# A two-layer model with a selective scan: gates and split weights through DRAM, and two VectorE steps moved to other engines

### What does this kernel compute?

```python
proj = hidden_states @ W_in.T
u, gate = jnp.split(proj, 2, axis=-1)
...                                     # u: causal convolution over 4 tokens
u = jax.nn.silu(jnp.transpose(x, (0, 2, 1)) + conv_b)
ssm_p = u @ Wx.T
dt, Bm, Cm = jnp.split(ssm_p, [R, R + N], axis=-1)
...                                     # each of the three is normalised
delta = jax.nn.softplus(dt @ Wdt.T + dt_bias)

def step(state, xs):
    d_t, B_t, C_t, u_t = xs
    dA = jnp.exp(d_t[..., None] * A)
    state = dA * state + (d_t * u_t)[..., None] * B_t[:, None, :]
    y_t = jnp.einsum('bdn,bn->bd', state, C_t)
    return (state, y_t)
...
y = jnp.swapaxes(ys, 0, 1) + u * D_param
y = y * jax.nn.silu(gate)
return y @ W_out.T
```

### What does the change do?

- The end of y: TensorE adds u times D as a ninth step of its sum, with a diagonal matrix that ScalarE makes for each tile; ScalarE then copies the sum from PSUM. VectorE's operation is gone.
- The sum of the two parts of softplus is made by GpSimd, after the third dBu of a tile; ScalarE writes the second part to SBUF for it.
- The projections of units 1 to 3 use three float32r matmuls for one of float32. The split weights, made in the first projection, are stored to DRAM there and loaded in the later ones; the low parts of the activations are made by VectorE.
- The gates, which lay in SBUF for all tiles, go to DRAM and come back tile by tile. This makes the room for the rest.
- The prefetch of the weights of the last stage goes from 6 to 8 half rows. Some semaphores are merged.

```diff
-HALVES = 6
+HALVES = 8
-        sg = sb("l1_sg", [P, DT, BANK])
-        xT = sb("l1_xT", [P, KT, BANK])
+        sg_new = sb("l1_sg_new", [P, 2, BANK])
+        sg_old = sb("l1_sg_old", [P, 2, BANK])
+        xT = sb("l1_xT", [P, 2 * KT, BANK])
...
             def w_u(K, i):
-                sp.dma_start(ring[:, 0, :], slice3(a["w_in"], i)).then_inc(s_winu, 16)
+                sp.dma_start(ws[:, 0, :, :].bitcast(FP), parts_of(i)).then_inc(s_winu, 16)
...
+            def keep_parts(i, slot):
+
+                for part, w in enumerate((wh, wl)):
+                    sp.dma_start(ws_dram[bass.ds(i + DT * slot, 1), :, part, :].rearrange("a p n -> p (a n)"),
+                                 w[:, slot, :].bitcast(FP)).then_inc(s_wst[slot], 16)
+
+            def keep_gate(K, i, par):
+
+                sp.wait_ge(s_sg, K * DT + i + 2)
+                sp.dma_start(slice3(sg_dram, K * DT + i), sg_new[:, par, :]).then_inc(s_sgs[par], 16)
+
+            def gate_load(K, j, par):
+                sp.dma_start(sg_old[:, par, :], slice3(sg_dram, K * DT + j)).then_inc(s_sgl[par], 16)
+
+            def project_0_transfers(i, par, more):
+                for slot in range(2):
+                    sp.wait_ge(s_wl[slot], i + 1)
+                    if more:
+                        w_raw(i + 1, slot)
+                    keep_parts(i, slot)
+                    if slot == 0 and not (isinstance(i, int) and i == 0):
+                        keep_gate(0, i - 1, 1 - par)
...
-                def gated(j, K=K):
+                def gated(j, par, half, K=K):
+
+                    pool.wait_ge(s_sgl[par], (half + (K * (DT // 2) + 1)) * 16)
                     pool.wait_ge(s_yt, K * DT + j + 2)
-                    nc.gpsimd.tensor_tensor(tile(u, j), tile(u, j), tile(sg, j), ALU.mult).then_inc(s_y, 1)
+                    apart(pool, s_apart_pool)
+                    nc.gpsimd.tensor_tensor(tile(u, j), tile(u, j), sg_old[:, par, :], ALU.mult).then_inc(s_y, 1)
...
                         if q == 1 and early >= 1:
-                            gated(j - 1)
+                            gated(j - 1, 1 - par, half - (1 - par))
+                        if q == DELTA_AFTER and last is not True:
+                            pool.wait_ge(s_spl, m + 2)
+                            nc.gpsimd.tensor_tensor(delta[:, 1 - par, :], spl[:], delta[:, 1 - par, :], ALU.add)\
+                                .then_inc(s_delta, 1)
...
-                ins = nc.tensor.matmul(ps[:, bank, :], ring[:, slot, P * k:P * k + P], xT[:, k, :],
-                                       start=(k == 0), stop=(k == KT - 1))
+                for n, (part, x) in enumerate(((0, Th), (0, Tl), (1, Th))):
+                    ins = nc.tensor.matmul(ps[:, bank, :], ws[:, slot, part, P * k:P * k + P], x[:, k, :],
+                                           start=(k == 0 and n == 0), stop=(k == KT - 1 and n == 2))
...
-                                                   start=(at_ == 0 and n == 0), stop=(at_ == 7))
+                                                   start=(at_ == 0 and n == 0), stop=False)
+                        if at_ == 7:
+                            pe.wait_ge(s_diag, m + 1)
+                            ins = nc.tensor.matmul(ps[:, YB, :], diag[:, par, :], tile(u, j), start=False, stop=True)
...
-                    nc.scalar.activation(ps[:, DL, :], spl[:], ACT.Ln, bias=1.0).then_inc(s_spl, 1)
+                    nc.scalar.activation(ps[:, DL, :] if isinstance(j, int) and j == 0 else spl[:], spl[:], ACT.Ln, bias=1.0).then_inc(s_spl, 1)
...
             def high_weights(i, slot):
 
                 act.wait_ge((s_winu, s_wing)[slot], 16 * i + 16)
+                if not (isinstance(i, int) and i == 0):
+                    act.wait_ge(s_wst[slot], 32 * i)
...
+                def skip_weights(j, par):
+                    nc.scalar.activation(diag[:, par, :], ident[:], ACT.Copy, scale=column(j, D_P)).then_inc(s_diag, 1)
+
+                def take_y(j, K=K):
+
+                    act.wait_ge(s_sum, (K * DT + j) * 8 + 16)
+                    apart(act, s_apart_act)
+                    nc.scalar.activation(tile(u, j), ps[:, YB, :], ACT.Copy).then_inc(s_yt, 1)
...
                         if 3 <= n < 7 and not last:
                             softplus(K, j + 1, 1 - par, n - 3)
+                        if n == 1:
+                            skip_weights(j, par)
+                        if n == 3 and early >= 1:
+                            take_y(j - 1)
...
             project_norm(1, 4)
+            low_tiles(8, range(4), Tl, Th, s_Tl)
...
-                        if p == 1 and early >= 1:
-                            finish_y(K, j - 1)
-                        if p == DELTA_AT and not last:
-                            make_delta(K, j + 1, 1 - par)
...
                 for t in range(4):
+                    if t == 2 and K + 2 < UNITS:
+                        low_tiles(x0 - 8, range(4), Tl, Th, s_Tl)
                     if t >= 2:
                         low_tiles(x0, (t - 2,))
```

More of the change, by code:

```diff
@@ L238, in _ @@
         def _(sp_):
-            sp_.wait_ge(s_xi0, 1)
+            sp_.wait_ge(s_index, 1)
             for k in range(ORDER):
@@ L272, in _ @@
         def _(pool):
-            nc.gpsimd.memset(xi[:], HID).then_inc(s_xi0, 1)
+            nc.gpsimd.memset(xi[:], HID).then_inc(s_index, 1)
             identity(nc, pool, ident[:], s_const)
@@ L279, in _ @@
             nc.gpsimd.tensor_copy(iota[:], iota_i[:]).then_inc(s_const, 1)
-            pool.wait_ge(s_idx, 1)
+            pool.wait_ge(s_index, 4)
             def gather(c, tt, k):
@@ L320, in _ @@
             pe.wait_ge(s_const, 2)
-            pe.wait_ge(s_xf, 1)
+            pe.wait_ge(s_index, 2)
             for k in range(ORDER):
                 ins = nc.tensor.transpose(ps[:, 0, 16 * k:16 * k + 16], xf[:, k, :], ident[0:16, 0:16])
-            ins.then_inc(s_ixT, 1)
-            pe.wait_ge(s_idx, 1)
+            ins.then_inc(s_index, 1)
+            pe.wait_ge(s_index, 4)
             def transposes(src, bank, x_done):
@@ L565, in _ @@
                 ins = ts_(xf[:, k, :], xi[:, k, :], float(k * VOC1), None, ALU.add)
-            ins.then_inc(s_xf, 1)
-            dve.wait_ge(s_ixT, 1)
+            ins.then_inc(s_index, 1)
+            dve.wait_ge(s_index, 3)
             nc.vector.tensor_copy(idx[:].rearrange("p g k -> p k g"),
-                                  ps[:, 0, 0:16 * ORDER].rearrange("p (k g) -> p k g", g=16)).then_inc(s_idx, 1)
+                                  ps[:, 0, 0:16 * ORDER].rearrange("p (k g) -> p k g", g=16)).then_inc(s_index, 1)
             dve.wait_ge(s_const, 6)
@@ L736 @@
 CONV_AT = 6
-DELTA_AT = 3
+DELTA_AFTER = 2
 PROJECT_AT = (0, 8, 8, 10, 12, 14, 16, 16, 16)
@@ L748, with layer1 @@
 TURN_AT = 23
-HALVES = 6
-def layer1(nc, a, h_dram, y_dram, wf_dram, out):
+HALVES = 8
+def layer1(nc, a, h_dram, y_dram, sg_dram, ws_dram, wf_dram, out):
     with ExitStack() as ctx:
@@ L783, in layer1 @@
         u = sb("l1_u", [P, DT, BANK])
-        sg = sb("l1_sg", [P, DT, BANK])
-        xT = sb("l1_xT", [P, KT, BANK])
+        sg_new = sb("l1_sg_new", [P, 2, BANK])
+        sg_old = sb("l1_sg_old", [P, 2, BANK])
+        xT_at = -(-nc.sbuf_base // 32) * 32
+        xT = sb("l1_xT", [P, 2 * KT, BANK])
         g_at = -(-nc.sbuf_base // 32) * 32
         g = sb("l1_g", [P, 4, 2, BANK])
-        ring = sb("l1_ring", [P, 2, HID])
+        ring_at = -(-nc.sbuf_base // 32) * 32
+        ring = sb("l1_ring", [P, 4, HID])
         s3 = sb("l1_s3", [P, 4, BANK])
         spl = sb("l1_spl", [P, BANK])
-        up_at = nc.sbuf_base
         up = sb("l1_up", [P, TAPS - 1 + BANK])
         taps = sb("l1_taps", [P, TAPS, P])
+        diag = sb("l1_diag", [P, 2, P])
         stats = sb("l1_stats", [P, 8, 2, 6])
@@ L806, in layer1 @@
         KB = 1024
+        Th = at("Th", 0, [P, KT, BANK], FR, base=xT_at)
+        Tl = at("Tl", 16 * KB, [P, KT, BANK], FR, base=xT_at)
+        ws = at("w_in_parts", 0, [P, 2, 2, HID], FR, base=ring_at)
         rep = at("rep", 0, [P, 2 * NS, BANK])
@@ L838, in layer1 @@
         sums = ps[:, UB:UB + 2, :].rearrange("p h n -> p (h n)")
-        halves = [ring[:, n // 2, BANK * (n % 2):BANK * (n % 2) + BANK] for n in range(4)]
-        halves += [at(f"late_half{n}", n * 2 * KB, [P, BANK], base=up_at)[:] for n in range(HALVES - 4)]
+        halves = [ring[:, n // 2, BANK * (n % 2):BANK * (n % 2) + BANK] for n in range(HALVES)]
         def column(j, n):
@@ L853, in slice3, with parts_of @@
             return t[bass.ds(j, 1), :, :].rearrange("a p n -> p (a n)")
+        def parts_of(j):
+            return ws_dram[bass.ds(j, 1), :, :, :].rearrange("a p s n -> p (a s) n")
         s_const = sem("const")
@@ L872, in layer1 @@
         s_up = sem("up_in")
-        s_edge = sem("edge")
+        s_diag = sem("diag")
         s_conv = sem("conv")
@@ L877, in layer1 @@
         s_sg = sem("sg_s")
+        s_sgs = [sem(f"sg_stored{n}") for n in range(2)]
```

(108 more changed lines are left out.)

9 lines of the change are left out of this document (2 added, 7 removed).

### Where does the old version spend its time?

The page is one execution under the profiler, slowest core; times in us unless marked ns, Lnnn a source line. Parts: engine busy times, 40 slices in busy tenths (PEclk is TensorE's granted clock), DMA queues, the critical chain, the costliest instruction groups (busy, mean ns, idle before and its releaser), DMA issues.

```text
span 3534.4 us, 30197 instructions
## 1 busy us (share of the span) xinstructions
PE 3113.0 (88%) x8668; PEld 1612.7 (46%) x8668; DVE 2568.9 (73%) x2715; ACT 1567.1 (44%) x2778; POOL 1805.7 (51%) x758
## 2 busy tenths in 40 slices
PE   3699999698799999988999999889999978778787
PEld 1344444486344444763444447634444433333275
DVE  2555553343899996459999964599999499999834
ACT  2232331243566664235666642356666343444321
POOL 6133120000688884008888840088888287877600
PEclk9799999899899999988999999889999989899898
DMA  8323410222011112440111124201111134334251
GB/s 221 64 60 84 83 24 24 89 97 88 16 46 46 46 46 84 153 140 25 46 46 43 42 91 152 84 25 46 46 49 47 65 102 132 101 127 138 75 187 71
DMA packets 112289, 278.74 MB, mean 79 GB/s; under 512 B 12678, under 2 KB 28608, under 8 KB 112064
## 3 DMA queue, kind: packets, MB, share of 16 engines
q1 hardware_dynamic: 102976, 244.00, 20.6%
q0 software_dynamic: 9216, 33.56, 4.9%
HBM read 239.76 MB, written 37.75 MB: 79 GB/s over the span
## 4 chain that ended last, share of the span: by engine, by line
PE 33%; DVE 28%; ACT 9%; issue 8%; POOL 1%; ACTq 1%; DVEq 1%; DMA 0%; POOLq 0%; SPq 0%
DVE l_ps L1817 19%; PE l_ps L1369 11%; PE l_ps L1206 11%; DVE l_g L1835 7%; PE l_ps L1342 4%; PE l_ps L1219 3%; PE l_ps L1296 3%; ACT l_ps L1589 2%; ACT L1490 1%; POOL l_dBu L1179 1%; ACT l_s L1444 1%; ACT l_spl L1446 1%; ACT l_taps L1456 1%; PE l_ps L1200 1%; ACT l_u L1490 1%
## 5 line engine op out<-in xcount | busy, mean ns | idle before, releaser
L1179 POOL TENSOR_TENSOR l_dBu<-l_s,l_rep 128x2048 f32<-128x2048 f32 x256 | 1160.4, 4534 | 58.5 <-DVE l_ps L1817 58.1
L1342 PE MATMUL l_ps<-l_g,l_ident 128*128 128x512 f32 x1536 | 790.0, 640 | 171.7 <-DVE l_g L1835 170.0
L1589 ACT ACTIVATE l_ps<-l_s,l_cols 128x512 f32<-128x512 f32 x1024 | 676.6, 683 | 438.2 <-DVE l_g L1835 405.9
L1219 PE MATMUL l_ps<-l_xT,l_ring 128*128 128x512 f32 x1536 | 701.2, 595 | 3.4 <-ACT l_u L1490 3.4
L1835 DVE TENSOR_TENSOR l_g<-l_ps,l_rep 128x1024 f32<-128x1024 f32 x512 | 625.4, 1221 | 27.8
L1817 DVE TENSOR_TENSOR_SCAN l_ps<-l_ps,l_state,l_dBu 128x512 f32<-128x512 f32 x512 | 630.5, 1275 | 4.9 <-ACT l_ps L1589 4.3
L1817 DVE TENSOR_TENSOR_SCAN l_ps<-l_ps,l_dBu 128x512 f32<-128x512 f32 x512 | 598.4, 1214 | 0.2
L1342 PEld LDWEIGHTS l_ps<-l_g,l_ident 128*128 128x128 f32 x1536 | 300.2, 202 | 607.0 <-issue 387.7
L1219 PEld LDWEIGHTS l_ps<-l_xT,l_ring 128*128 128x128 f32 x1536 | 287.9, 190 | 384.4 <-issue 382.2
L1171 POOL TENSOR_TENSOR l_s<-l_s,l_u 128x512 f32<-128x512 f32 x64 | 81.7, 1276 | 728.1 <-DVE l_rep L1789 728.1
L1164 POOL TENSOR_TENSOR l_g<-l_g 128x512 f32<-128x512 f32 x256 | 325.1, 1270 | 51.6 <-DVE l_g L1835 41.5
(11 more groups left out here) (221 smaller groups left out, 3922.6 us busy)
## 6 DMA issues: line engine op xcount, KB each, us to landing
l_ring<-in_w_in SPq DMA_DIRECT2D x128, 512.0 KB, 3.5
l_w_out_rows<-in_w_out SPq DMA_DIRECT2D x48, 512.0 KB, 3.7
l_ring<-in_w_out SPq DMA_DIRECT2D x88, 256.0 KB, 3.0
gated_y<-l_u SPq DMA_DIRECT2D x64, 256.0 KB, 2.1
l_yr<-gated_y SPq DMA_DIRECT2D x48, 256.0 KB, 2.6
l_g<-in_scales SPq DMA_DIRECT2D x24, 512.0 KB, 4.5
l_late_half<-in_w_out SPq DMA_DIRECT2D x40, 256.0 KB, 3.2
l_ring<-ffn_weights SPq DMA_DIRECT2D x40, 256.0 KB, 2.9
```

Of the source, the lines that this page charges most:

```text
L1179: nc.gpsimd.tensor_tensor(dBu[:, q % 2, :, :], du[:, par, :].unsqueeze(1).to_broadcast([P, 4, BANK]), rep[:, 4 * q:4 * q + 4, :], ALU.mult ...
L1219: ins = nc.tensor.matmul(ps[:, bank, :], ring[:, slot, P * k:P * k + P], xT[:, k, :], start=(k == 0), stop=(k == KT - 1))
L1342: ins = nc.tensor.matmul(ps[:, YB, :], ident[:], g[:, p % 4, n, :], start=(at_ == 0 and n == 0), stop=(at_ == 7))
L1589: nc.scalar.activation(ps[:, HB + n % 4, :], delta[:, par, :], ACT.Exp, scale=column(j, A_0 + n))\
```

### What were the times without the change?

| what | value |
| --- | --- |
| time, median of 3 runs | 3534.84 us (3532.77 to 3537.1) |
| time of the profiled execution | 3536.26 us |
| its span | 3534.4 us, mean granted TensorE clock 0.944 |
| PE (TensorE) busy | 3113.0 us (88%) |
| DVE (VectorE) busy | 2568.9 us (73%) |
| POOL (GpSimd) busy | 1805.7 us (51%) |
| ACT (ScalarE) busy | 1567.1 us (44%) |
| chain that ended last, by engine | PE 33%, DVE 28%, ACT 9%, issue 8% |

### Faster or slower?

New time over old: 1.0036, so close to no change.

The changed kernel takes 3548.95 us (median of 6 runs, 3544.22 to 3549.78), the kernel before 3533.81 us beside it (6 runs). The ratio is 1.0036, with a 95% interval from 1.0025 to 1.0048: slower by 0.4%. The profiled execution has a span of 3547.8 us, 13.4 us more than before.

What follows compares the result with a forecast made beforehand. VectorE paces the scan stages, and ScalarE was expected to bind once VectorE was freed. 3535 - 10 (unit 1) + 6 (last unit) + 20 (stores) + 16 (low parts) - 9 (projection tail) = 3558 us, 8 in 10 between 3510 and 3590.

Steps and rivals of the forecast that it cites:

- 1.2 us a tile to be had on VectorE, 77 us over 64 tiles: Scan stages: removing the end of y and the delta sum frees VectorE by this much, if nothing else binds.
- the forecast's other side: Scan stages: ScalarE has slack, VectorE keeps 1.2 us every tile, stores hide: about 3470 us; chance of faster 0.25.
- Nothing won in units 0 and 2: Scan stages of units 0 and 2: the copy of y, about 0.6 us, delays ScalarE's decay 4; no gain counted.
- 10 us won in unit 1: Scan stage of unit 1, where ScalarE keeps no states: about 10 us gained.
- 6 us lost in the last unit: Last unit: delta product, already awaited by ScalarE, stands behind one more matmul and the copy: 6 us lost.
- 20 us for the stores in the first projection: First projection: added stores bring DMA to 310 GB/s, near a full 326 GB/s; 20 us added.
- 16 us for the low parts of the activations, 9 back from the faster projection tail: Eight VectorE operations of about 0.7 us, three times while TensorE waits: 16 us lost; faster tail between units returns 9.
- GpSimd keeps up: Scan stages: GpSimd gets 1.3 us more a tile and keeps up; no cost counted.

### Why was the prediction right in the whole, and where its terms were off?

The forecast was 3558 us, slower by 23; measured were 3548.95, slower by 15. The main cause is the one it named. VectorE, the engine that paces the scan stages, was freed of two operations a tile, but one of them came back as a copy on ScalarE that stands between the first step of softplus and the fifth decay (decay 4), and VectorE waits for that decay. In the changed kernel VectorE waits 57.8 us ahead of its scans for ScalarE; before, all idle time there was 5.1 us. So the four scan stages came out even (1922.2 us before, 1923.1 after), and of the 13.4 us by which the profiled execution is longer, 12.5 lie outside them; 9.1 of these came with the move of y too, as the last point but one of the list below shows. Two runs show the cause. With only the order of ScalarE's own work changed, the softplus steps one decay later, the kernel took 3501.80 us, 1.0% less than before the change. With the end of y alone put back on VectorE it took 3519.07 us, 0.5% less than before. So moving the end of y cost 29.9 us in the order in which it was made, and the rest of the change was worth about 0.5%, 17.5 us. Putting the softplus sum alone back on VectorE cost 21.8 us, so that move is enough to account for all of it. The float32r projections and the way through DRAM show no gain of their own; no run took them out by themselves.

- **1.2 us a tile to be had on VectorE, 77 us over 64 tiles.** Too much. In the tile read before the change, pairs of scans start 3.51 us apart (1201.34 and 1204.85), and 4.02 and 3.96 us apart around the two operations (1204.85 to 1208.87, 1212.41 to 1216.37): 0.96 us a tile. With the softplus steps one decay later, which took the waits out of units 0 to 2, the four scan stages were 39.2 us shorter than before (1883.0 to 1922.2), so the 3470 us of the forecast's other side were not within reach of that order either.
- **Nothing won in units 0 and 2.** Forecast: decay 4 had a third of a microsecond of slack, and a copy of 0.6 us fills it and more. Right: the stages went from 464.4 and 464.3 to 463.9 us. The wait for decay 4 is 0.69 us and the pair of scans 0.24 us longer, which is as much as was won on VectorE in a tile.
- **10 us won in unit 1.** Right: 7.8. ScalarE keeps no states there, and its decays come in time in most tiles; VectorE waits 3.6 us in all.
- **6 us lost in the last unit.** The mechanism was right, the size low: 9.6. ScalarE's wait for the delta product behind the new matmul grew from 79.3 to 93.7 us, and VectorE waited 37.0 us for decays. Without that matmul, the copy still there, the last unit took 511.7 us instead of 523.0, less than the 513.4 of before.
- **20 us for the stores in the first projection.** Wrong: nothing. The matmuls of that stretch took 175.79 us, before 175.74. The forecast divided 3.4 MB by 11 us a tile, found 310 GB/s close to a ceiling worked out from one window, 326 GB/s, and took nearness to it for a cost. The window shows 286 GB/s at a DMA share of 0.80, and the same division now gives 358 GB/s, so the ceiling read from the low share was no firm figure. The traffic would have cost time only where work waits for it, and in the list of waits of that stretch the one wait for a transfer is a load's, 0.6 us.
- **16 us for the low parts of the activations, 9 back from the faster projection tail.** Forecast 7 in all, measured 12.5 outside the scan stages. The low parts were sized too high. At the end of unit 0 the transposes that follow start right behind the eight subtractions, 3.3 us late (the chain of work has that gap of 3.26 us, and nothing in its place before); the gap is 3.27 us at the end of unit 1, and 2.2 us ahead of the first scan stage, some 8.7 us together and not 16. With y put back on VectorE the tail at the end of unit 0 took 11.13 us in place of 13.97, about a third of the 9, and the time outside the scan stages was only 3.4 us more than before (one profiled execution each). The other 9.1 us came with the move of y. What the forecast left out is the copy of the last tile's y, which stands on ScalarE behind a copy that waits for TensorE: it started 12.9 us after the last scan did, while with y on VectorE the same step started after 5.7 us and the output product began 2.9 us earlier after the last scan. With y on VectorE the stretches between units 0, 1 and 2 were 4.6 and 4.7 us shorter. Of that, 1.9 us each time is the output product itself, which took 89.0 us in place of 87.1; its granted clock was 0.98 in place of 1.00 of TensorE's 2.4 GHz. Why is open: with the softplus steps one decay later the product behind unit 0 began as late, and yet ran at 1.00 and took 87.4 us.
- **GpSimd keeps up.** Right: no scan of the changed kernel waits for dBu in the list of waits, and giving GpSimd the softplus sum was a gain of 21.8 us.

The errors point both ways: some 27 us too many for the stores and the low parts, and too few for the last unit (3.6 us), for unit 1 (2.2) and for the ends of the units (the 9.1 that came with the move of y). That the scan stages would win nothing was forecast, and for the right reason. The loss outside them was forecast too, but mainly for the stores, which cost nothing; that the sum came within 10 us is in part luck, since it was nearer than its terms.

In units 0 to 2 the largest pieces of ScalarE's work just ahead of the tight place are two table loads a tile (ACT_TABLE_LOAD in its timeline), 1.28 us each. That the place is tight because of them is not shown: no run took them away. The Trainium skill, "ScalarE: Activation LUTs", section "What ACT_TABLE_LOAD costs", gives about 1283 ns for the load, which this trace agrees with, and another 1380 ns of drain for a switch, which it does not show: a load that starts at 1177.97, right behind a decay, is followed by the next activation at 1179.27.

### What carries over to other kernels?

When work is moved off the busiest engine, look at the place in the other engine's order where it lands, not at that engine's busy share: ScalarE was busy 44% and had a third of a microsecond where the copy was put. A move that gains nothing may only need another place in the order; here a shift of four small operations by one decay was worth 47 us (3548.95 to 3501.80). And the last pass of a loop, where the neighbours' work thins out, needs its own look: there decays that VectorE was waiting for stood behind ScalarE operations that waited for TensorE, 37.0 us in the changed kernel and still 29.0 us in the better order.

### What was not expected of the hardware?

Through the first projection, DMA moved 286 GB/s in mean over 190 us, loads and stores mixed, three times the 88 GB/s of before, and the float32r matmuls beside it kept their pace to within 0.1 us in 175.8. On TensorE, three float32r matmuls of 128x128 by 128x512 take less time than one of plain float32. The projection behind unit 0's scans took 13.97 us for 32 instructions before (0.87 us for the two that make one float32 matmul), and 11.13 us for 48 float32r instructions with y back on VectorE (0.232 us each, 0.70 for three):

```profile
1380.64 13.97 PE l_ps L1219 x32
...
1378.02 11.13 PE l_ps L1283 x48
```

TensorE was busy 113.1 us less than before in that kernel (2999.9 to 3113.0), and 60.9 us less in the changed kernel, which has the matmul for u times D as well; the scan stages, where most of this lies, are paced by VectorE and ScalarE.
